# Seven products instead of eight for the first row group of the second and third FFN matrix

### What is the reference?

```python
def _L0_ffn_ref(x, w1_w, w1_s, w2_w, w2_s, h1_w, h1_s, h2_w, h2_s, w3_w, w3_s):
    h = jax.nn.silu(_tlin(x, w1_w, w1_s)) * _tlin(x, w2_w, w2_s)
    h = jax.nn.gelu(_tlin(h, h1_w, h1_s), approximate=False)   # 4096 x 4096
    h = jax.nn.gelu(_tlin(h, h2_w, h2_s), approximate=False)   # 4096 x 4096
    return _tlin(h, w3_w, w3_s)                                # 1024 x 4096

x = _layernorm(x + _L0_attn_ref(x, ...), axis=-1)              # x: 8 x 2048 x 1024
x = _layernorm(x + _L0_ffn_ref(x, ...), axis=-1)
```

### What was edited?

In the first row group of `h2` and of `w3` (`BORDER`, groups 16 and 32, in both token halves, so four groups) the seven products take the place of the eight. Group 0 stays plain. What a seven-product group needs is there earlier: during each group of `h1` and `h2` VectorE forms, for the chunk just computed, the difference T4 = B11 - T7 and the sum T7 + B22 beside the block of T6 (`stage_sums`), and three chunk rows go to DRAM and come back instead of two. T1 is summed for 15 chunks in group 15 (`early_t1`), the sixteenth chunks are done at the border (`last_chunks`), and T3 and the final T6 are formed there over all 16 chunks (`border_t3`, `border_t6`). The places of the operands are renumbered. The weight loads for the group behind a border group wait for the last reload (`d_rl[T7]`).

```diff
@@ -79,11 +79,12 @@
 NG = len(GROUPS)
 
 
-PLACE = {("h1", 0): (0, 1, 2, 3, 4, 5, 6), ("h2", 0): (7, 8, 2, 3, 4, 0, 1), ("w3", 0): (5, 6, 2, 3, 4, 7, 8),
-         ("h1", 1): (2, 3, 4, 5, 6, 7, 8), ("h2", 1): (0, 1, 4, 5, 6, 2, 3), ("w3", 1): (7, 8, 4, 5, 6, 0, 1)}
-ROWS_AT = {0: 0, 1: 2}
-
-PLAIN = (0, 16, 32)
+PLACE = {("h1", 0): (1, 0, 3, 2, 4, 5, 6), ("h2", 0): (7, 8, 3, 0, 4, 2, 1), ("w3", 0): (5, 6, 3, 8, 4, 0, 7),
+         ("h1", 1): (3, 0, 5, 4, 6, 7, 8), ("h2", 1): (1, 2, 5, 0, 6, 4, 3), ("w3", 1): (7, 8, 5, 2, 6, 0, 1)}
+ROWS_AT = {0: 1, 1: 3}
+
+PLAIN = (0,)
+BORDER = (16, 32)
 NEXT = {"h1": "h2", "h2": "w3"}
 
 
...
-    spd = nc.dram_tensor("spd", [4, 128, 15, 1024], BF16, kind="Internal").ap()
+    spd = nc.dram_tensor("spd", [4, 3, 128, 7680], BF16, kind="Internal").ap()
...
-        d_rl = [sem("d_rl0"), sem("d_rl1")]
+        d_rl = {o: sem(f"d_rl{o}") for o in (T6, T4, T7)}
+        v_d, v_u, v_d15 = sem("v_d"), sem("v_u"), sem("v_d15")
...
@@ -469,7 +471,20 @@
             return k // 4 + 1 if k < 32 else WFROM[0] // 2 + (k - 32) // 4 + 1
 
         def staged(g):
-            return TP[:] if g == 0 else unit(10 + g % 2, 0, 1024)
+
+            return VRS[:].bitcast(BF16)[:, 0:1536] if g == 0 else unit(10 + g % 2, 0, 1536)
+
+        def sums_at(tb, g):
+
+            return 13 * tb + {0: 0, 16: 5, 32: 9}[g]
+
+        def staged_sums(tb, g):
+
+            return 30 * tb + 15 * (g // 16) + g % 16 + 1
+
+        def last_chunk(tb, g):
+
+            return 2 * tb + g // 16
 
         def banks(G):
...
@@ -517,24 +532,29 @@
                     q.wait_ge(v_nrm, 8 * n + oc + 1)
                     q.dma_start(out=yTr[:, oc, (n - 4) * TW:(n - 3) * TW], in_=ln_row(n, oc)).then_inc(d_out, 16)
 
+            def load_residual(tb, m):
+                q.dma_start(out=unit(10).rearrange("p (w c t) -> p w c t", w=2, c=2),
+                            in_=x1r[:, 2 * tb:2 * tb + 2, m::4, :]).then_inc(d_res, 16)
+
             q.wait_ge(d_xs, 64)
             for tb in range(2):
                 for li, kind in enumerate(("h1", "h2")):
                     k = 2 * tb + li
                     for m in range(15):
-                        q.wait_ge(s_g, 4 * gh(tb, 16 * li + m) + 2)
-                        q.dma_start(out=spd[k, :, m, :], in_=staged(16 * li + m)).then_inc(d_sp[m % 2], 16)
+                        q.wait_ge(v_u, staged_sums(tb, 16 * li + m))
+                        q.dma_start(out=spd[k, :, :, m * 512:m * 512 + 512].rearrange("j p q -> p j q"),
+                                    in_=staged(16 * li + m).rearrange("p (j q) -> p j q", j=3)).then_inc(d_sp[m % 2], 16)
                     q.wait_ge(d_sp[0], 16 * 8 * (k + 1))
                     q.wait_ge(d_sp[1], 16 * 7 * (k + 1))
-                    for j, o in enumerate((T7, T6)):
-                        q.wait_ge(p_pr, prod(tb, 16 * li + 15, j + 1))
+                    for o, j, after in ((T6, 1, 1), (T4, 2, 2), (T7, 0, 4)):
+                        q.wait_ge(p_pr, prod(tb, 16 * li + 15, after))
                         q.dma_start(out=place(PLACE[NEXT[kind], tb][o], 0, 15),
-                                    in_=spd[k, :, :, j * 512:(j + 1) * 512]).then_inc(d_rl[j], 16)
-                for m in range(4):
-                    if m > 0:
-                        q.wait_ge(v_r, 16 * tb + 4 * m)
-                    q.dma_start(out=unit(10).rearrange("p (w c t) -> p w c t", w=2, c=2),
-                                in_=x1r[:, 2 * tb:2 * tb + 2, m::4, :]).then_inc(d_res, 16)
+                                    in_=spd[k, j].rearrange("p (i q) -> p i q", q=512)).then_inc(d_rl[o], 16)
+                        if li == 1 and o == T4:
+                            load_residual(tb, 0)
+                for m in range(1, 4):
+                    q.wait_ge(v_r, 16 * tb + 4 * m)
+                    load_residual(tb, m)
                 if tb == 0:
                     for i, u in enumerate(XU):
                         q.wait_ge(p_pr, prod(0, 35, 1 if i == 3 else 0))
...
@@ -636,6 +656,8 @@
                 for i in range(1, NG):
                     if i > 1:
                         g.wait_ge(p_pr, prod(tb, i - 1))
+                        if i - 1 in BORDER:
+                            g.wait_ge(d_rl[T7], 16 * (2 * tb + (i - 1) // 16))
                         for role in ("A11", "A12", "A21"):
                             load_block(tb, i, role)
                     g.wait_ge(p_pr, prod(tb, i - 1, 1))
...
@@ -848,9 +870,17 @@
                         t.wait_ge(v_c, 5 * n + 3)
                         t.wait_ge(v_s, 5 * n + 5)
                     if g - 1 in PLAIN and k >= 2:
-                        t.wait_ge(v_t, 15 * tb + 5 * (g // 16) + k - 1)
+                        t.wait_ge(v_t, sums_at(tb, g - 1) + k - 1)
+                    elif g in BORDER and k >= 2:
+                        t.wait_ge(v_t, sums_at(tb, g) + (1, 1, 3, 2, 4)[k - 2])
+                        if k in (3, 5):
+                            t.wait_ge(d_rl[o], 16 * (2 * tb + g // 16))
+                    elif g in BORDER and k == 1:
+                        t.wait_ge(s_g, 4 * gh(tb, g))
                     u = unit_of(tb, g, role)
                     for c in range(16):
+                        if g in BORDER and k == 0 and c == 15:
+                            t.wait_ge(s_g, 4 * gh(tb, g))
                         mm = t.matmul(bank, unit(u, c * 128, 128), opnd(kind, tb, o, c), start=(c == 0 and k < 3),
                                       stop=(c == 15), skip_group_check=True)
                     mm.then_inc(p_pr, 1)
@@ -858,7 +888,6 @@
             def plain(tb, g):
 
                 kind, m = GROUPS[g]
-                hh = gh(tb, g)
                 Y, W, X = banks(g)
                 Z = PS[6][:]
                 banks_free(tb, g)
@@ -867,17 +896,11 @@
                 for k, (bank, role, o) in enumerate(((Y, "A11", B11), (Z, "A21", B11), (X, "A12", B22), (W, "A22", B22),
                                                      (Y, "A12", T7), (Z, "A22", T7), (X, "A11", T6), (W, "A21", T6))):
                     u = unit_of(tb, g, role)
-                    if k == 0 and g == 0:
+                    if k == 0:
                         t.wait_ge(v_g, 4 * pair_no(tb, 15))
-                    elif k == 0:
-                        t.wait_ge(s_g, 4 * (hh - 1))
-                    elif k in (4, 6) and g > 0:
-                        t.wait_ge(d_rl[k // 2 - 2], 16 * (2 * tb + g // 16))
                     for c in range(16):
-                        if k == 0 and c == 15 and g == 0:
+                        if k == 0 and c == 15:
                             t.wait_ge(v_g, 4 * pair_no(tb, 15) + 4)
-                        elif k == 0 and c == 15:
-                            t.wait_ge(s_g, 4 * hh)
                         mm = t.matmul(bank, unit(u, c * 128, 128), opnd(kind, tb, o, c), start=(c == 0 and k < 4),
                                       stop=(c == 15), skip_group_check=True)
                     mm.then_inc(p_pr, 1)
...
+            def halves(tb, g, dst, one, two, op):
+                p = PLACE[GROUPS[g][0], tb]
+                v.tensor_tensor(place(p[dst], 0, 8), place(p[one], 0, 8), place(p[two], 0, 8), op)
+                v.tensor_tensor(place(p[dst], 8, 8), place(p[one], 8, 8), place(p[two], 8, 8), op).then_inc(v_t, 1)
+
             def sum_t1(tb, g):
-                p = PLACE[GROUPS[g][0], tb]
-                if g == 0:
-                    v.wait_ge(v_g, 4 * pair_no(tb, 15) + 4)
-                else:
-                    v.wait_ge(s_g, 4 * gh(tb, g))
-                v.tensor_tensor(place(p[T1], 0, 8), place(p[B11], 0, 8), place(p[B22], 0, 8), ALU.add)
-                v.tensor_tensor(place(p[T1], 8, 8), place(p[B11], 8, 8), place(p[B22], 8, 8), ALU.add).then_inc(v_t, 1)
+                v.wait_ge(v_g, 4 * pair_no(tb, 15) + 4)
+                halves(tb, g, T1, B11, B22, ALU.add)
 
             def diff_t4(tb, g):
-                p = PLACE[GROUPS[g][0], tb]
-                if g > 0:
-                    v.wait_ge(d_rl[0], 16 * (2 * tb + g // 16))
...
                 v.wait_ge(p_pr, prod(tb, g, 8))
-                v.wait_ge(v_t, 15 * tb + 5 * (g // 16) + 3)
-                v.tensor_tensor(place(p[T6], 0, 8), place(p[B11], 0, 8), place(p[T6], 0, 8), ALU.add)
-                v.tensor_tensor(place(p[T6], 8, 8), place(p[B11], 8, 8), place(p[T6], 8, 8), ALU.add).then_inc(v_t, 1)
+                v.wait_ge(v_t, sums_at(tb, g) + 3)
+                halves(tb, g, T6, B11, T6, ALU.add)
+
+            def stage_sums(tb, g):
+
+                kind, m = GROUPS[g]
+                nxt = NEXT[kind]
+                st = staged(g)
+                v.wait_ge(s_g, 4 * gh(tb, g) + 4)
+                v.tensor_tensor(st[:, 1024:1536], opnd(nxt, tb, B11, m), st[:, 0:512], ALU.subtract).then_inc(v_d, 1)
+                v.wait_ge(v_d, staged_sums(tb, g))
+                v.tensor_tensor(st[:, 0:512], st[:, 0:512], opnd(nxt, tb, B22, m), ALU.add).then_inc(v_u, 1)
+
```

(90 more changed lines are left out.)

### Where does the old version spend its time?

The page is one execution under the profiler, slowest core; times in us unless marked ns, Lnnn a source line. Parts: engine busy times, 40 slices in busy tenths (PEclk is TensorE's granted clock), DMA queues, the critical chain, the costliest instruction groups (busy, mean ns, idle before and its releaser), DMA issues.

```text
span 2512.2 us, 33947 instructions; the slowest of 8 cores (2499.1 to 2512.2 us)
## 1 busy us (share of the span) xinstructions
PE 2456.5 (98%) x12100; PEld 1141.7 (45%) x12336; DVE 1287.0 (51%) x1591; ACT 605.4 (24%) x955; POOL 257.8 (10%) x444
## 2 busy tenths in 40 slices
PE   7999999999999999999999999999999999999998
PEld 3444444444444444444444444444444444444446
DVE  3566557773334344333438798734333353433385
ACT  4343434521111111111111344311111111111113
POOL 2000002201010010101100122111010100101000
PEclk9999999999999999999999999999999999999999
DMA  9554457845564665556484678454554745455663
GB/s 157 93 101 66 86 135 101 118 72 96 98 105 87 106 145 104 97 96 109 87 167 87 125 133 117 76 109 85 104 98 96 160 87 109 87 105 99 127 128 97
DMA packets 128018, 267.37 MB, mean 106 GB/s; under 512 B 9456, under 2 KB 68976, under 8 KB 127344
## 3 DMA queue, kind: packets, MB, share of 16 engines
q0 software_dynamic: 88704, 205.55, 50.6%
q1 hardware_dynamic: 39152, 59.64, 7.2%
HBM read 442.36 MB, written 28.31 MB: 187 GB/s over the span
## 4 chain that ended last, share of the span: by engine, by line
PE 88%; DVE 5%; DMA 3%; issue 3%; ACT 1%; POOL 0%; DVEq 0%; ACTq 0%; SPq 0%; POOLq 0%
PE PS L854 58%; PE PS L813 11%; PE PS L881 6%; PE PS L663 3%; PE PS L699 3%; PE PS L680 2%; DMA R<-x1d 1%; PE PS L775 1%; PE PS L945 1%; DMA R<-wc 1%; DMA PB<-w3p 1%; PE PS L689 1%; PE PS L671 1%; DVE R L1136 1%; DVE R L1362 0%
## 5 line engine op out<-in xcount | busy, mean ns | idle before, releaser
L854 PE MATMUL PS<-R,PB 128*128 128x512 bf16 x5175 | 1142.5, 379 | 6.7 <-DVE TMPA L1200 1.1
L854 PEld LDWEIGHTS PS<-R,PB 128*128 128x128 bf16 x5280 | 516.4, 98 | 624.5 <-issue 2.0
L1200 DVE TENSOR_TENSOR TMPA<-TMPA,PS 128x512 f32<-128x512 f32 x65 | 44.7, 688 | 371.1 <-PE PS L854 371.1
L854 PE MATMUL PS<-X1T,PB 128*128 128x512 bf16 x923 | 207.9, 379 | 2.0 <-DVE TMPA L1207 1.0
L854 PE MATMUL PS<-R 128*128 128x512 bf16 x861 | 193.7, 379 | 1.0
L1661 ACT ACTIVATE R<-TMPA,CFS 128x512 bf16<-128x512 f32 x118 | 85.2, 722 | 374.2 <-DVE TMPA L1200 220.9
L1193 DVE TENSOR_TENSOR TMPA<-PS,TMPA 128x512 f32<-128x512 f32 x65 | 44.9, 691 | 238.1 <-PE PS L854 238.0
L854 PEld LDWEIGHTS PS<-X1T,PB 128*128 128x128 bf16 x944 | 92.3, 98 | 112.3 <-issue 1.2
L854 PEld LDWEIGHTS PS<-R 128*128 128x128 bf16 x880 | 86.1, 98 | 103.8
L1684 ACT COPY MB<-PS 128x512 f32<-128x512 f32 x65 | 38.1, 586 | 390.8 <-PE PS L854 390.8
L1223 DVE TENSOR_TENSOR PS<-MB,PS 128x512 f32<-128x512 f32 x65 | 45.2, 696 | 161.5 <-PE PS L854 161.5
(11 more groups left out here) (236 smaller groups left out, 2702.9 us busy)
## 6 DMA issues: line engine op xcount, KB each, us to landing
PB<-h2p POOLq DMA_DIRECT2D x96, 512.0 KB, 10.9
PB<-h1p POOLq DMA_DIRECT2D x92, 512.0 KB, 10.9
PB<-w POOLq DMA_DIRECT2D x100, 256.0 KB, 5.7
R<-h1p POOLq DMA_DIRECT2D x36, 512.0 KB, 9.3
R<-h2p POOLq DMA_DIRECT2D x32, 512.0 KB, 9.9
spd<-R SPq DMA_DIRECT2D x58, 256.0 KB, 2.0
PB<-w3p POOLq DMA_DIRECT2D x24, 512.0 KB, 11.8
R<-spd SPq DMA_DIRECT2D x6, 1920.0 KB, 27.3
```

What stands on the lines that cost most here:

```text
L854: mm = t.matmul(bank, unit(u, c * 128, 128), opnd(kind, tb, o, c), start=(c == 0 and k < 3), stop=(c == 15), skip_group_check=True)
```

### How fast was the old version?

| what | value |
|---|---|
| time, median of 3 runs | 2514.78 us (2513.46 to 2562.38) |
| time of the profiled execution | 2513.77 us |
| span of the profiled execution, slowest core (core 2) | 2512.2 us |
| spans of the 8 cores | 2499.1 to 2512.2 us |
| TensorE busy (matmul) | 2456.5 us, 98% |
| VectorE busy | 1287.0 us, 51% |
| ScalarE busy | 605.4 us, 24% |
| chain that ended last: TensorE | 88% |
| granted TensorE clock of the cores | 0.996 to 0.999 of full speed |

### Faster or slower?

The kernel now needs 1.0% more time.

The kernel became slower. The times of the changed kernel lie at 2532.0 to 2533.4 us in three runs, against 2513.5 to 2516.8 us in most runs of the kernel before; the ratio is 1.010, with a 95% interval of 1.0071 to 1.0129. The range that was forecast (2500 to 2519 us) missed it.

A forecast was written before the change was run, and what follows sets the result against it. The prediction took TensorE to bound the kernel where the change acts. Saving 13.8 us on products and losing 8 us to border stalls made it 6 us faster, at 2508 us, with a range of 2500 to 2519 us.

The forecast's parts named there:

- the four removed products: In the four border groups, one product of 16 matmuls less each: 4 x 3.45 = 13.8 us saved, all on the path.
- The added sums: On VectorE, the sums that the change adds fit into its idle time, at no cost.
- The third reload: In the full DMA stretch at a border, another 1.97 MB takes about 6 us of all engines.
- The weights of the next group are held by the last reload: At each border, weights wait for the last reload; the first weight sum precedes the VectorE result needed by the seventh product.
- The stall: Ahead of the seventh product in each border group, TensorE waits about 3 us; some 8 us (0 to 14) over four borders.
- the forecast sum: VectorE's first weight sum of the next group, at the first border, estimated at about 931 to 932 us.
- the borders of `w3` were to stall less: The second border has other traffic and reloads partly into contiguous places, so four borders give back some 8 us.
- its sentence on the other side: At each border, reloads end later through a full queue and later stores; stalls of 6 to 7 us, ending at about 2527 us.

### Why was the prediction wrong?

The main cause of the measured outcome: in each of the four border groups (the first row groups of `h2` and `w3`, in both token halves) TensorE stood still for some 6 us ahead of the seventh product (25.0 us in all on core 6) and then worked for about 4 us at half clock. Together this costs more than the 13.8 us that the four removed products save. It stood still because a third operand has to come back from DRAM through DMA engines that are full in this stretch. The weights of the next group come behind it, and VectorE's sum of them comes ahead of a result that the seventh product needs. With that one reload cut to a fifteenth and all else left, the kernel took 2501.3 us instead of 2532.7, 14 us faster than before the change (2515.5 us).

Point by point, by what the prediction claimed:

- The four removed products are worth 4 x 3.45 = 13.8 us. Right: with the third reload cut to one chunk of fifteen the kernel took 2501.3 us, and with the weight loads behind the border groups cut to a sixteenth and no longer held back 2501.4 to 2505.0 us, against 2515.5 and 2515.2 us for the kernel before in the same rounds.
- The added sums fit into VectorE's idle time. Right in their length, as the 2501.4 to 2505.0 us of the run with small weight loads show, where all these sums are made. But the last of them now comes ahead of the last store and makes it late, which is not in this claim (see below).
- The third reload takes about 6 us of all DMA engines. Right: from 880 to 965 us the reloading queue took 22.1 us of them (core 6) against 15.2 us (core 2 before), with the larger stores in it.
- The weights of the next group are held by the last reload, and VectorE's first weight sum stands ahead of a result that the seventh product needs. Right, and it was the chain of the trace. Putting that result, a subtraction, ahead of the sum took the waits on cores 4 to 7 from 21.4 to 26.3 us down to 10.7 to 20.5, and the kernel to 2520 to 2526 us.
- The stall is about 3 us for each border, 8 us over four, since VectorE's first weight sum runs 22 to 23 us after the border group begins. This is the step that failed: the stall was 3.8 to 8.0 us over all cores and borders and 5.8 us in the mean. It fell short in three places. First, from the start of that sum to the seventh product there are 2.2 us (935.28 to 937.46 us on core 6), so the forecast sum alone makes a stall of about 4 us. Core 7 shows it: at its first border the sum ran 22.6 us after the start, as forecast, and TensorE waited 3.87 us. Second, the sum was mostly later than that, 26.4 us on core 6. The estimate let the third reload be added behind reloads that start when they did before, and they start 15.6 us later on core 6. The chunk of the last store now waits for VectorE's sums, so it is stored after the weight loads of the next group have been issued. Behind these the store took 14.15 us on core 6, where the store before the change took 2.0, and the DMA engines then ran nearly empty for 3 to 4 us ahead of the reloads. With the last slot filled two groups sooner and every byte still moved the kernel took 2522.8 us, so this is worth about 10 us. Third, the borders of `w3` were to stall less because of their other traffic. They did not: on cores 5 to 7 TensorE waited 5.5 to 7.8 us there. The prediction named the late store in its sentence on the other side, with 6 to 7 us for a border and an end at 2527 us. That sentence had the mechanism and nearly the stall, but not the clock, and it was not the forecast.
- The fall of the clock was in no sum; it is a term that the prediction left at nothing. In the idle time the granted clock went from 1.00 to 0.50, from 2.4 to 1.2 GHz, and the 16 matmuls behind the stall took 5.70 us in place of 3.6. At three borders of core 6 this cost 2.1 to 2.5 us each. The sum nearly closes on that core: -13.8 us for the products, +25.8 us of waits (0.8 of them for a reload) less 4.6 us of such waits before, is +7.4 us; measured was +15.4 us (2526.0 against 2510.6). The 8.0 us between them are about what four times 2.1 to 2.5 us of lower clock make. The Trainium skill, "TensorE: Matmul & The Clock Gate", section "Loop structure matters more than you think", warns of the same thing: a long wait for a DMA lets the PE go cold, and the next matmul runs cold. This trace agrees; here TensorE waited for VectorE, and VectorE for the DMA.

The prices do not add up. Cutting the third reload gave 31 us, filling the slot early 10, turning VectorE's order 8, and the loss to be removed was 32 us (13.8 + 18). Each shortens one and the same chain (late store, reloads, weights, sum, subtraction, product), and once it is short enough for the border group the rest is free. The third reload alone was long enough to decide this: with all three reloads whole and early the kernel was still 7 us slower than before the change. The late store alone was not: with it in place but the third reload cut, core 6 had no stall at the borders and core 7 had 4.9 us in all.

The gate that the change put ahead of the weight loads, their wait for the last reload, looked like the culprit in the trace, and was not. Without it the kernel took 2548.6 to 2552.8 us, and TensorE waited 45.3 us for the reloads on core 7. The engines are full, and the gate chooses who is late; at the first border of core 7 the fourth product was late by 12.3 us without it, and the seventh by 3.87 us with it. A gate that opens earlier, at the second reload, was not tried. The Trainium skill, "DMA: Bandwidth & Descriptors", section "Issuing engines are not separate DMA queues", says that transfers issued from different engines run on the same 16 DMA engines and interleave. The trace agrees: without the gate the engines were busy at a share of 1.02 with both queues in flight, and moved 180 GB/s, while TensorE waited for one of them.

### What carries over to other kernels?

Where a change moves an operand through DRAM to save arithmetic, price the transfer against the DMA engines of that very stretch, and draw the chain from the last store through the reload to whatever is made to wait behind it; here a saved product of 3.45 us was bought with 6 us of a full DMA stretch. A store whose landing starts a reload is better issued ahead of the big loads of its group than behind them (about 10 us here over four borders). And a stall of TensorE costs more than its length: add what the next matmuls lose at the lower clock.

### What did the runs show of the hardware?

A store of 384 KB, issued 3.5 us after three weight loads and together with a fourth, took 14.15 us on core 6 and 11.6 us on core 7. Before the change one of 256 KB, issued 5.8 us ahead of such loads, took 2.0 us; no run separates how much of the difference is due to its size. The reloads, with nothing beside them, moved 334 GB/s at a DMA share of 1.04, in pieces of 1 KB on the SBUF side, while the weight loads with their cast, by the count of bytes written, moved 213 GB/s at 1.06. With both in flight it was 180 GB/s at 1.02. After a stall of 3.87 us on core 7 the clock was at 0.50 as it was after one of 6.76 us on core 6, and on core 7 the following 16 matmuls took 6.22 us, against 5.70 us on core 6.
